# A graph network's last stage: indices copied earlier, transposed tiles copied by four, a signal per bank of products

### What does this kernel compute?

```python
def _L1_gnn_ref(x, edge_index, edge_type, edge_time, basis, comp, root, bias, tp_w, tp_b, gamma, beta):
    W = jnp.einsum('rb,bio->rio', comp, basis)
    msg = x[src]
    seg = dst * r + edge_type
    agg = jax.ops.segment_sum(msg, seg, num_segments=n * r)
    cnt = jax.ops.segment_sum(jnp.ones_like(seg, dtype=x.dtype), seg, num_segments=n * r)
    agg = (agg / jnp.maximum(cnt, 1.0)[:, None]).reshape(n, r, d)
    x_rgcn = jnp.einsum('nrd,rdo->no', agg, W) + x @ root + bias
    ...
    agg_t = jax.ops.segment_sum(msg * w[:, None], dst, num_segments=n)
    deg = jax.ops.segment_sum(jnp.ones_like(dst, dtype=x.dtype), dst, num_segments=n)
    x_time = agg_t / jnp.clip(deg, 1.0)[:, None]
    h = jax.nn.relu(x_rgcn + x_time @ tp_w + tp_b)
    mu = h.mean(-1, keepdims=True)
    var = ((h - mu) ** 2).mean(-1, keepdims=True)
    return (h - mu) * jax.lax.rsqrt(var + LN_EPS) * gamma + beta

h = jnp.maximum(_layernorm(x, axis=-1), 0.0)
x = x + _L1_gnn_ref(h, edge_index, edge_type_16, edge_weight, ...)
```

### What does the change do?

ScalarE copies the indices of the first block right after the third pass, and not behind the transposed tiles. Four transposes share one bank and are copied to h2T at once. In block_product the count transpose comes before the relation matmuls and carries s_blk; each bank of four relation products has a signal of its own (s_rels), for which VectorE waits before it adds that bank.

```diff
@@ ScalarE, end of the third pass
                         take_gathered(NG - ND - 1)
+                        a.copy(idxs, srcC[:, 0:BLC]).then_inc(s_idx, 4)
@@ ScalarE, transposed tiles
-            for t in range(NT):
-                act.wait_ge(s_htp, t + 1)
-                a.copy(h2T[:, t * P:(t + 1) * P], bank[4 + t % 2][:, 0:P]).then_inc(s_htd, 1)
+            for n, t in enumerate(range(0, NT, 4)):
+                t1 = min(t + 4, NT)
+                act.wait_ge(s_htp, t1)
+                a.copy(h2T[:, t * P:t1 * P], bank[4 + n % 2][:, 0:(t1 - t) * P]).then_inc(s_htd, 1)
             with act.If(fast == 1):
-                a.copy(idxs, srcC[:, 0:BLC]).then_inc(s_idx, 4)
@@ ScalarE, block
                         if q == 0 and not first:
-                            act.wait_ge(s_blk, b)
+                            act.wait_ge(s_rels, b * (R // 4))
@@ VectorE, result
                     for r in range(R):
+                        if r % 4 == 0:
+                            dve.wait_ge(s_rels, b * (R // 4) + (r // 4 + 1))
                         there(2 + r)
@@ TensorE, transposes
-                if t >= 2:
-                    pe.wait_ge(s_htd, t - 1)
-                t_.transpose(bank[4 + t % 2][:, 0:P], H[:, t, :], ident).then_inc(s_htp, 1)
+                if t >= 8 and t % 4 == 0:
+                    pe.wait_ge(s_htd, t // 4 - 1)
+                t_.transpose(bank[4 + t // 4 % 2][:, t % 4 * P:(t % 4 + 1) * P], H[:, t, :], ident).then_inc(s_htp, 1)
             with pe.If(fast == 1):
-                pe.wait_ge(s_htd, NT)
+                pe.wait_ge(s_htd, -(-NT // 4))
@@ TensorE, block_product
+                    t_.matmul(mixed[:, 2 * F:2 * F + R], cntT, ident[0:R, 0:R], start=True, stop=True,
+                              skip_group_check=True).then_inc(s_blk, 1)
                     for r in range(R):
-                        t_.matmul(bank[4 + r // 4][:, (r % 4) * F:(r % 4 + 1) * F], aggn[:, r, :], Wr[:, r, :],
-                                  start=True, stop=True, skip_group_check=True)
-                    mm = t_.matmul(mixed[:, 2 * F:2 * F + R], cntT, ident[0:R, 0:R], start=True, stop=True,
-                                   skip_group_check=True)
-                    mm.then_inc(s_blk, 1)
+                        mm = t_.matmul(bank[4 + r // 4][:, (r % 4) * F:(r % 4 + 1) * F], aggn[:, r, :], Wr[:, r, :],
+                                       start=True, stop=True, skip_group_check=True)
+                        if r % 4 == 3:
+                            mm.then_inc(s_rels, 1)
```

More of the change, by code:

```diff
@@ L342, in gnn_kernel @@
         s_gate, s_gate2, s_gate3 = sem("gate"), sem("gate2"), sem("gate3")
-        s_timd, s_blk, s_fin, s_var, s_rt, s_res, s_out = (
-            sem(n) for n in ("timd", "blk", "fin", "var", "rt", "res", "out"))
+        s_timd, s_blk, s_rels, s_fin, s_var, s_rt, s_res, s_out = (
+            sem(n) for n in ("timd", "blk", "rels", "fin", "var", "rt", "res", "out"))
         v_tab, v_ixs, v_ready, v_eqs, v_ohs, v_used, v_agg = (
```

### What did one profiled run look like?

One profiled execution on the slowest core, in us unless ns is written; L12 is line 12 of the kernel. 1 busy time (PEld: TensorE's weight loads), 2 busy tenths in 40 slices (PEclk: granted clock), 3 DMA queues, 4 the chain that ended last, 5 costly groups with the idle time before them and its releaser, 6 DMA issues.

```text
span 1888.3 us, 42881 instructions
## 1 busy us (share of the span) xinstructions
PE 1497.4 (79%) x16186; PEld 1112.0 (59%) x16186; DVE 1184.6 (63%) x3769; ACT 361.6 (19%) x829; POOL 1133.4 (60%) x1087
## 2 busy tenths in 40 slices
PE   3746998996888889568888887888778888878876
PEld 3634665555766768445556665566556666556654
DVE  7989996506898987535545555555554545554554
ACT  7164555001222221410100000000010000000000
POOL 1500000893777775067777777777777777777772
PEclk9976999997699999657778888788887888787887
DMA  4301300321111111123223232222223232232221
GB/s 119 100 1 83 138 2 15 141 78 42 48 48 46 49 48 40 52 68 80 79 79 81 79 81 79 81 78 80 79 79 79 79 80 79 79 80 80 79 79 35
DMA packets 65420, 133.05 MB, mean 70 GB/s; under 512 B 19891, under 2 KB 45478, under 8 KB 64055
## 3 DMA queue, kind: packets, MB, share of 16 engines
q0 software_dynamic: 47280, 99.19, 19.6%
q1 hardware_dynamic: 18052, 32.56, 5.1%
HBM read 114.44 MB, written 17.24 MB: 70 GB/s over the span
## 4 chain that ended last, share of the span: by engine, by line
PE 31%; POOL 26%; DVE 17%; issue 16%; DMA 7%; ACT 2%; DVEq 1%; POOLq 0%; SPq 0%; ACTq 0%
POOL arena L579 18%; PE bank L1694 9%; POOL H L558 7%; PE bank L1515 7%; DMA arena<-table_scratch,arena 5%; DVE oh_words L855 4%; DVE arena L1085 4%; PE bank L1714 3%; PE bank L1697 2%; PE bank L1699 2%; PE bank L1492 2%; PE bank L1519 1%; DVE arena L707 1%; PE bank L1532 1%; DMA H<-table_scratch,H 1%
## 5 line engine op out<-in xcount | busy, mean ns | idle before, releaser
L579 POOL DMA_INDIRECT arena<-table_scratch,arena x831 | 797.2, 959 | 316.5 <-issue 231.5
L1694 PE MATMUL bank<-arena 128*128 128x256 bf16 (+15 forms) x3369 | 593.6, 284 | 49.7 <-DMA arena<-table_scratch,arena 49.2
L1697 PE MATMUL bank<-arena 128*128 128x48 bf16 x2493 | 508.8, 225 | 0.0
L1694 PEld LDWEIGHTS bank<-arena 128*128 128x128 bf16 x3369 | 314.8, 110 | 133.6 <-DMA arena<-table_scratch,arena 61.0
L1060 DVE TENSOR_TENSOR arena<-arena 128x80 bf16<-128x80 bf16 (+1 forms) x342 | 86.7, 295 | 380.3 <-PE bank L1699 377.1
L1697 PEld LDWEIGHTS bank<-arena 128*128 128x128 bf16 x2493 | 278.9, 112 | 1.5 <-issue 0.2
L558 POOL DMA_INDIRECT H<-table_scratch,H x196 | 215.8, 1101 | 64.8 <-issue 53.9
L1515 PE MATMUL bank<-arena,H 128*128 128x400 bf16 x1200 | 235.6, 338 | 3.1 <-DVE H L392 3.1
L1373 ACT COPY arena<-bank 128x512 f32<-128x512 f32 x98 | 59.0, 602 | 877.5 <-PE bank L1699 877.5
L1064 DVE TENSOR_SCALAR arena<-iota_h,arena 128x256 bf16<-128x256 int16 x831 | 180.5, 296 | 0.0
L1699 PE MATMUL bank<-arena 128*16 128x16 bf16 x831 | 157.1, 189 | 0.0
(11 more groups left out here) (248 smaller groups left out, 1900.2 us busy)
## 6 DMA issues: line engine op xcount, KB each, us to landing
arena<-table_scratch,arena POOLq DMA_INDIRECT x831
spill_scratch<-arena SPq DMA_DIRECT2D x4, 2500.0 KB, 8.0
arena<-spill_scratch SPq DMA_DIRECT2D x4, 2500.0 KB, 8.9
H<-table_scratch,H POOLq DMA_INDIRECT x196
table_scratch<-H SPq DMA_DIRECT2D x5, 480.0 KB, 2.9
table_scratch<-H SPq DMA_DIRECT2D x1, 1600.0 KB, 7.1
out_dram<-arena SPq DMA_DIRECT2D x24, 64.0 KB
edge_scratch<-arena SPq DMA_DIRECT2D x1, 1160.2 KB
```

The lines of the kernel that those rows point to most:

```text
L579: g.indirect_dma_start(ring[:, n, :], None, table3, bass.IndirectOffsetOnAxis(ap=idxs[:, n:n + 1], axis=0)).then_inc(landed[n // RJ], 16)
L1694: t_.matmul(bank[q % 2][:, (a0 - q * QD) * R:(a1 - q * QD) * R], row, seg[:, (a0 - d0) * R:(a1 - d0) * R], start=False, stop=False, skip_g ...
L1697: t_.matmul(bank[2][:, 0:3 * P].rearrange("p (k d) -> p k d", d=P)[:, :, d0:d0 + RD], row, tim, start=False, stop=False, skip_group_check= ...
```

### How long did it take before?

| what | value |
|---|---|
| time, median of 3 | 1887.73 us (1882.48 to 1890.85) |
| profiled execution, time | 1890.28 us |
| profiled execution, span | 1888.3 us |
| busy: TensorE matmul, VectorE | 1497.4 us (79%), 1184.6 us (63%) |
| busy: GpSimd, ScalarE | 1133.4 us (60%), 361.6 us (19%) |
| mean granted TensorE clock | 0.841 |

### Did it help?

The kernel needs nearly the same time, 0.47% less.

The changed kernel takes 1878.14 us (median of 7, 1875.14 to 1880.87) against 1886.79 us before (median of 7, 1882.48 to 1890.85): a ratio of 0.9953, 95% interval 0.9937 to 0.997, so 8.65 us less. The profiled execution took 1875.14 us with a span of 1873.0 us; busy are TensorE 1521.8 us (1497.4 before), VectorE 1182.4, GpSimd 1133.0 and ScalarE 358.5 us; the mean granted TensorE clock is 0.829 (0.841 before).

A forecast was written before the change was run, and what follows sets the result against it. The prediction took GpSimd's gathers to bound the last stage, leaving gains only before the first and after the last: 5.0 + 4.9 + 0.8 = 10.7 us, so 1877 us, range 1871 to 1883 us.

The forecast's parts named there:

- GpSimd sets the pace of the last stage: Last stage, 24 full blocks: gathers follow at 1.26 us, so blocks keep their length and signals only move VectorE's waiting.
- The first gather moves 5 us forward: Start of the last stage: seven copies replace 25 and end near 802, so all gathers come 5 us earlier.
- The additions start after the first bank: Last block's product: with four signals VectorE adds from about 1871.1, each bank's matmuls staying ahead of its additions; 4.9 us.
- the copy ahead of them no longer waits for the root of the block before: End of the last stage: ScalarE's copy at 1865.94 can follow the last chunk's matmul, which ended at 1864.99; 0.8 us.
- The strongest way to slower: VectorE's PSUM reads between matmuls stretch 831 gathers by some 0.02 us, costing 17 us: 1894 us; slower by over 0.5% 0.05.
- Faster by over 0.5%: Whole kernel time: chance 0.59 of a gain over 0.5%, against 0.36 within 0.5% and 0.05 slower by over 0.5%.

### Why was the prediction right, and where a term was off?

The main cause of the measured outcome, 1886.79 to 1878.14 us (ratio 0.9953, interval 0.9937 to 0.997), is that two one-time stretches before the first and after the last gather of the last stage got shorter, while GpSimd's gathers keep the 1049 us between them. With the tile copies by four alone the kernel took 5.1 us less than before; with the signals per bank alone, 4.2 us less; with the early index copy alone, nothing (ratio 1.0003). The prediction of 1877 us, from 1871 to 1883 us, held the time, and its sum of 10.7 us was some 2 us too large against the medians.

- *GpSimd sets the pace of the last stage, so signals inside the blocks give nothing there.* Right. 159 gathers in 200 us before and after, and 1049.05 against 1049.51 us from first to last gather (1049.1 us with the signals alone). What TensorE no longer waits for VectorE (112.2 us, now 31.8 us) it waits for gathered rows (35.6 us, now 85.1 us) and loses to a lower clock (0.82 before and 0.78 after, from 1000 to 1600 us). With the last of every five gathers left out, the signals moved that stretch from 947.5 to 877.4 us: in the full kernel the gathers hide their worth.
- *The first gather moves 5 us forward, as seven copies in place of 25 end when the table lands.* Right. From the first transpose of the third pass's sums to the first gather 38.6 us became 33.9 us, 4.8 us in these two traces. The prediction had the copies end near 802 on the time scale of before, and they ended at 796.64 in an execution that was 5.4 us early: 802.0. The prediction didn't say which of the two moved copies mattered; the runs did: the tile copies alone gave 34.0 us, the index copy alone 38.4 us.
- *The additions start after the first bank, and stay behind the products: 4.9 us; the copy ahead of them no longer waits for the root of the block before: 0.8 us.* The mechanism was right; the size of the first bank is the term that was off. The copy came 1.0 us earlier (8.64 to 7.64 us behind the start of the last gather). But the first bank was taken as 1.4 us, a quarter of the 5.50 us that the relation products took before, and VectorE started 2.1 us into them, in the changed kernel and with the signals alone. The granted clock was 0.50 over those 2.1 us in both, as it had been before, and rose only later (1.00 from 1861.20 on in the changed kernel), so the 5.50 us are the mean of a slow and a fast part. With the signals alone VectorE waited for the second bank too, which also ran at 0.50. The end gained 4.7 us there and 5.6 us in the changed kernel. That the second lies so near the 5.7 us predicted is in part luck: the root, time and count products ahead of the first bank took 1.78 us there, as the clock fell only near 1857.5; with the signals alone they took 2.5 us, all at 0.50.
- *The strongest way to slower, VectorE's earlier PSUM reads stretching each gather by 0.02 us.* It did not come, and no row had given the 0.02 us: the median gather is 946 ns before and after, and the stage between first and last gather lengthened by 0.46 us, not 17 us.
- *Faster by over 0.5% was given 0.59, within 0.5% 0.36.* The measured 0.47% lies just on the other side, in an interval that covers the bound. With the end at 4.7 to 5.6 us and the start at 4.6 to 4.8 us the sum sits at that bound, so the two chances should have stood nearer to each other.

### What carries over to other kernels?

Find the engine that issues without a pause in a loop, and count what a change frees inside that loop as nothing while that engine stays the limit; count in full what it takes off before the loop's first and after its last round, where nothing runs beside it. Price the first part of a run of matmuls by the clock of its own rows, and not as a share of the whole run. Where two waits end within a microsecond of each other, the trace names only the later one: ask of each what would hold the engine if that one were gone, or take them away one at a time. To see whether a gain is hidden or absent, thin the limiting work and try the change again.

### What did the runs show of the hardware?

The granted TensorE clock moved when the waits moved. From 1000 to 1600 us it was 0.81 to 0.83 before, and 0.80 to 0.83 with either part of the start alone; with the signals it was 0.76 to 0.80, where one long wait for VectorE in each block (up to 5.1 us before) gave way to more numerous ones for gathers (76 of up to 2.8 us). With one gather in five left out, where TensorE hardly waits for gathers, it was 0.89 to 0.91. The clock's two levels are 1.2 and 2.4 GHz; these are means of stretches that hold both. Between the first and the last gather of the full kernel the lower clock costs nothing, since gathers are the limit; but TensorE's work in a block, some 36 us in the changed kernel, took 31.9 us of a block with the same signals and one gather in five left out. At the end nothing hides the clock. In the changed kernel it was 1.00 up to the last chunk's matmul at 1855.20; TensorE then waited 1.45 us for ScalarE's copies, and from 1857.50 to 1860.54 it was 0.50, which is 1.2 GHz. VectorE's first addition stood 2.1 us behind the first of these relation products; inside a block, at 1414.69 and a clock of 1.00, it was 1.29 us. The Trainium skill, TensorE: Matmul & The Clock Gate, section "What's actually happening", says that the gate passes clock pulses by how busy the array has lately been. The end of the changed kernel agrees. The share of busy time over a long stretch does not settle the clock, though: with one gather in five left out it was 0.91 at 180.0 us busy of 200 with the signals, and still 0.90 at 163.7 us with a single signal, while the kernel before had 0.81 at 164.7 us. For the signals in the full kernel, where the same work in the same time ran at a lower clock, no run here tells which of the waits lowered it.

A row of a gather on GpSimd is not the gather's duration. The Trainium skill, Perfetto Trace Analysis, section "DMA Instruction — SWDGE (GPSIMD)", says that the profiler ends such a row when the descriptors are made, and not when the data are there. The trace agrees. In the chain of waits of the kernel before (start, us, what), the gather whose row begins at 1414.54 and lasts 0.95 us stands as

```profile
1414.54 2.60 DMA arena<-table_scratch,arena
1417.19 0.39 PE bank L1694
```

and TensorE takes its rows up 2.65 us after the start, 1.7 us after the row has ended. So the pace of the gathers is 1.26 us while each takes more than twice that to land. The first chunk of the stage, which needs five gathers, likewise starts at 816.11, 2.65 us behind the start of the fifth at 813.46.
